# An eight-image wavelet attention and full attention kernel: the hand-written order of work on TensorE, ScalarE and VectorE is written anew

## The chip, the cores and the metric

The kernel runs on one core of one Trainium2 chip. A core has five engines that each work through their own list of instructions in order: PE (TensorE, matrix products), DVE (VectorE), ACT (ScalarE), POOL (GpSimd) and SP (SyncE, here the issuer of DMAs). They meet only at semaphores. The metric is the device time of one launch in microseconds (us), of which the median of several runs is given.

## The reference

`x` is 8 images of 128 channels by 64x64 points, float32. Two blocks follow each other. Cut to what matters:

```python
# block 0, on each image
x1, x2, x3, x4 = x[:, :, 0::2, 0::2], x[:, :, 1::2, 0::2], x[:, :, 0::2, 1::2], x[:, :, 1::2, 1::2]
ll = (x1 + x2 + x3 + x4) * 0.5                    # 128 channels, 1024 points; lh, hl, hh alike: "high"
q, k, v = heads(conv1x1(ll, qkv_w))               # 8 heads of 16; q and k of unit length
attn = q @ k.T * 16 ** -0.5                       # 1024 x 1024 for each head
attn = where(attn in top 512 of its row, attn, -1e9)
ll_out = group_norm(conv1x1(softmax(attn) @ v, proj_w))
y = silu(group_norm(depthwise3x3(high)))          # 384 channels
high = high + alpha * group_norm(conv1x1(y, pw_w))
out = x + 0.1 * inverse_wavelet(ll + ll_out, high)
out = out + 0.1 * group_norm(conv1x1(gelu(group_norm(conv1x1(out, w1))), w2))
# block 1, on each image
q, k, v = Wq @ out, Wk @ out, Wv @ out            # q and k of 16 dimensions, 4096 points
out = out + gamma * (Wo @ (softmax(q.T @ k) @ v)) # 4096 x 4096, no mask
```

## The kernel before

Block 0 of image b and block 1 of image b-1 run beside each other. The program is a chain of two kinds of stages, each present on every engine:

- `slots(b, l0, l1)` holds eight **heads**. Head h of image b (sparse attention over 1024 points) is fused with chunk h-1 of image b-1 (512 of the 4096 queries of the full attention). Image 0 has no partner and runs `alone()`; after image 7 a last `slots(8, ...)` has chunks only. `first()` starts a fused stage, `search(h)` is the repeated part, `closing()` finishes the last head.
- `between(f, n, fin, opn)`, called a **boundary** here, finishes image f (projection, high bands, inverse wavelet, the feed-forward part with its gelu, then q, k and v of block 1) and opens image n (its q, k, v and the first scores). There are seven boundaries that do both, one before image 0 that only opens and one after image 7 that only finishes. Boundaries and fused stages of images 1 to 6 are one loop; image 7 is written out behind it.

In a **head** the sparse half goes: `score` (PE, L446), `evict` (ACT, L1175), counts against trial thresholds that narrow each row's 512th value (`count` on ACT, L1183; `update` on DVE, L1701), the exact search by sorted eights (`apart`, `flip`, `eight` L1760, `match`, `middle`, `threshold` L1836 to L1843, all DVE), the threshold's way back to rows (PE `turn` L490, ACT `turned` L1217, a DMA, PE `score_t` half by half L514), `half_e` (ACT exponential, L1235), `half_m` (DVE mask, L1857), `weigh` (PE, L524), `head_out` and `sums` (DVE, L1910 to L1921). The full half goes: 32 `maxima` (PE product L548, DVE row maximum L1928), `parts` (DVE, L1935 to L1939), `maxrow` (PE L555, ACT L1251, a DMA), 16 times `l1_score` (PE L566), `l1_exp` (ACT L1243) and `l1_weigh` (PE L582), then `l1_norm` (DVE), `l1_turn` (PE L594) and `l1_out` (DVE L1960). In `closing()` DVE also has `mix` (L1870 to L1885) and `base` (L1895), which make the wavelet bands of the next image, and POOL works on the same image's planes.

In a **boundary** DVE has 18 `taps` of the depthwise 3x3 (L2420, L2423), the statistics of each group norm (`ffn1` L2346, `conv` L2436, `ffn2` L2353, `points` L2446), the adds (`add0` L2339, `add2` L2361, `part1` L2368 and L2371); ACT has the evictions of `ffn1` (L1441), `gelu` (L1449), `ffn2` (L1455), `silu` (L1537), `points` (L1546), `norm2` (L1462), `part0` (L1518), `qk1` (L1468), `part1` (L1475, L1478), `values1` (L1484); PE has `qk0` L1007, `ffn1`, `ffn2`, `points` L1072, `qk1` L976, `values1` L990 and the first eight scores of the next image (`score0`, L446). Two of its products leave the core and come back by DMA: the normalised q and k of block 0, once `part0` has written the last of them (SP stores them, L286, and loads three heads, L279; `score0(0)` waits for the first), and q and k of block 1 once `part1` is done (SP stores them, L406, and loads QP and KP, L410; `maxima(0, 0)` of the next stage waits for the last).

The order on PE, ACT and DVE is nothing but the order in which these calls are written. There is no scheduler. Each call waits on semaphores for its inputs and for its buffer, and what is written behind it on the same engine waits with it.

## Time and profile before

| what | value |
|---|---|
| median of 3 runs | 5672.72 us (5660.11 to 5675.16) |
| span of the profiled execution | 5667.7 us, 92692 instructions |
| PE busy | 4766.2 us (84%), x30180 |
| DVE busy | 4618.9 us (81%), x9087 |
| ACT busy | 4256.4 us (75%), x6779 |
| POOL busy | 250.6 us (4%), x125 |
| TensorE clock granted, mean | 0.912 of full speed |

The profile follows one execution, whose span is 5667.7 us; that is 5.0 us below the median of the runs. In the page's view of 40 slices the three engines read 8 or 9 tenths in most slices, with a dip at every boundary (some 663 us apart), lower digits in image 0 and, on DVE and ACT, in the last chunks. A row of the timeline gives start, duration, engine, line, operation, tile names, shapes and a count; square brackets hold the engine's idle time just before, and what ended it. No engine is busy throughout, so the reader has to ask at each place which engine's work or which DMA the others wait for.

### The profile page before, as it was taken

How to read it: one execution, taken by the hardware profiler on the slowest of the kernel's cores; microseconds unless marked ns; L12 is line 12 of the kernel's file. 1: busy time of each engine (PE TensorE's matmuls, PEld its weight loads, DVE VectorE, ACT ScalarE, POOL GpSimd, SP SyncE). 2: the span in 40 equal slices, each digit the busy share in tenths (PEclk: the TensorE clock that was granted, in tenths of full speed). 3: DMA queues.
4: the chain of work that ended last, by engine and by line, in shares of the span. 5: the costliest groups of instructions: out<-in, count | busy, mean ns of one | idle time of the engine just before them, and what ended most of it. 6: DMA issues, size and time to landing. Idle time of an engine off the chain costs nothing.

```text
span 5667.7 us, 92692 instructions
## 1 busy us (share of the span) xinstructions
PE 4766.2 (84%) x30180; PEld 3123.3 (55%) x30180; DVE 4618.9 (81%) x9087; ACT 4256.4 (75%) x6779; POOL 250.6 (4%) x125
## 2 busy tenths in 40 slices
PE   4444899988999889988999889998899889997799
PEld 2001366654666456663666546664466636664588
DVE  4887799987999789986999879997799879996553
ACT  3883699948998499966999489884899669994333
POOL 2001000010000200010000100002000100000000
PEclk7555799998999989998999989999899989998899
DMA  1001200012001110012000120011100120001100
GB/s 68 7 11 50 74 15 16 15 56 76 16 20 43 59 43 18 16 61 74 15 15 13 58 76 16 20 43 50 51 16 18 59 75 15 15 13 43 36 12 16
DMA packets 104805, 199.97 MB, mean 35 GB/s; under 512 B 36632, under 2 KB 41656, under 8 KB 100184
## 3 DMA queue, kind: packets, MB, share of 16 engines
q1 hardware_dynamic: 104280, 193.56, 11.1%
q8 instruction: 257, 4.21, 0.3%
q14 instruction: 268, 2.20, 0.1%
HBM read 110.61 MB, written 82.05 MB: 34 GB/s over the span
## 4 chain that ended last, share of the span: by engine, by line
PE 41%; DVE 23%; ACT 15%; issue 14%; SPq 3%; DMA 3%; DVEq 0%; ACTq 0%; POOL 0%; POOLq 0%
PE PS L582 16%; ACT work L1183 7%; PE PS L548 5%; DVE M L1760 4%; DVE MX L1928 4%; PE PS L566 4%; ACT work L1243 3%; DVE work L1751 3%; PE PS L514 3%; PE PS L524 3%; DVE work L1743 2%; PE PS L1057 2%; ACT arena L1175 2%; DVE arena L1857 2%; DMA work<-TPT 1%
## 5 line engine op out<-in xcount | busy, mean ns | idle before, releaser
L582 PEld LDWEIGHTS PS<-V,work 128*128 128x128 f32 x16384 | 2106.7, 193 | 155.8 <-issue 7.0
L582 PE MATMUL PS<-V,work 128*128 128x129 f32 x16384 | 2125.2, 277 | 2.5 <-ACT work L1243 1.2
L1183 ACT ACTIVATE work<-arena,T 128x1024 bf16<-128x1024 f32 x1504 | 1725.8, 1150 | 22.7 <-DVE T L1671 18.8
L1928 DVE TENSOR_REDUCE MX<-PS 128x1 f32<-128x512 f32 x2048 | 1399.3, 687 | 249.6 <-PE PS L548 233.9
L1243 ACT ACTIVATE work<-PS 128x1024 f32<-128x1024 f32 x1024 | 1046.8, 1024 | 334.0 <-PE PS L566 332.3
L548 PE MATMUL PS<-KP,QP 96*128 96x512 bf16 x2048 | 845.5, 414 | 137.3 <-DVE MX L1928 95.3
L566 PE MATMUL PS<-QP,KP 99*128 99x512 bf16 x2048 | 624.6, 387 | 77.5 <-ACT work L1243 54.2
L1175 ACT ACTIVATE arena<-PS 128x1024 f32<-128x1024 f32 x512 | 523.2, 1022 | 216.7 <-PE PS L446 209.5
L1857 DVE SCALAR_TENSOR_TENSOR arena<-PS,work 128x512 f32<-128x512 f32 x896 | 606.2, 684 | 67.3 <-ACT work L1235 65.3
L1760 DVE MAX8 M<-work 128x8 f32<-128x512 f32 x1024 | 648.4, 682 | 1.0
L1235 ACT ACTIVATE work<-PS 128x512 f32<-128x512 f32 x896 | 530.8, 601 | 119.9 <-PE PS L514 116.1
L548 PEld LDWEIGHTS PS<-KP,QP 96*128 96x128 bf16 x2048 | 200.5, 98 | 543.8 <-DVE MX L1928 419.1
L446 PE MATMUL PS<-work 96*128 96x512 bf16 x1024 | 350.5, 428 | 175.2 <-ACT arena L1175 167.2
L514 PE MATMUL PS<-work 99*128 99x512 bf16 x896 | 337.3, 388 | 93.7 <-DVE arena L1857 54.2
L1743 DVE TENSOR_SCALAR work<-arena,T 128x1024 f32<-128x1024 f32 x512 | 378.4, 745 | 2.3
L1751 DVE TENSOR_SCALAR work<-work,FL 128x1024 uint32<-128x1024 uint32 x512 | 375.9, 747 | 1.0
L524 PE MATMUL PS<-arena,VT 128*17 128x256 f32 x4096 | 321.4, 411 | 10.0 <-DVE arena L1849 5.8
L566 PEld LDWEIGHTS PS<-QP,KP 99*128 99x128 bf16 x2048 | 185.0, 99 | 222.6 <-ACT work L1243 126.5
L1183 ACT ACTIVATION_READ_ACCUMULATOR work<-arena,T 128x1 f32 x1504 | 302.9, 201 | 0.0
L446 PEld LDWEIGHTS PS<-work 96*128 96x128 bf16 x1024 | 80.4, 102 | 329.9 <-ACT arena L1175 272.2
L514 PEld LDWEIGHTS PS<-work 99*128 99x128 bf16 x896 | 83.2, 98 | 222.1 <-DVE arena L1857 127.0
L2614 POOL TENSOR_TENSOR work<-work 128x1024 f32<-128x1024 f32 x8 | 22.5, 2814 | 3509.9 <-DMA work<-in_x 3509.9
(193 smaller groups left out, 4160.8 us busy)
## 6 DMA issues: line engine op xcount, KB each, us to landing
scr<-work SPq DMA_DIRECT2D x96, 256.0 KB
work<-scr SPq DMA_DIRECT2D x128, 192.0 KB, 2.8
work<-in_x SPq DMA_DIRECT2D x16, 1024.0 KB, 7.7
arena<-in_x SPq DMA_DIRECT2D x8, 2048.0 KB, 9.9
scrX<-arena SPq DMA_DIRECT2D x8, 2048.0 KB, 14.2
XR<-scrX SPq DMA_DIRECT2D x64, 256.0 KB, 2.8
out<-YO SPq DMA_DIRECT2D x64, 256.0 KB, 2.0
scrL<-work SPq DMA_DIRECT2D x24, 512.0 KB, 2.6
```

Source lines behind the costliest of these rows:

```text
L514: mm(PS[:, c, :], kp(h)[0:KA, 128 * mt:128 * mt + 128], qp(h)[0:KA, 512 * c:512 * c + 512], start=True, stop=True).then_inc(s["st" if c el ...
L548: mm(PS[:, maxbank(c, k, l0), :], QP1[0:KS, c * 512 + 128 * i:c * 512 + 128 * i + 128], KP1[0:KS, 512 * w:512 * w + 512], start=True, stop ...
L566: last = mm(PS[:, pairbanks(k, l0) + t, :], KP1[0:KA, 128 * mt:128 * mt + 128], QP1[0:KA, j * 512:j * 512 + 512], start=True, stop=True)
L582: last = mm(PS[:, 5 + i // 2, 136 * (i % 2):136 * (i % 2) + 129], P1[:, (16 * j + k) % 3, t, 128 * i:128 * i + 128], V1[:, mt, :], start=( ...
L1175: A(scores(h, i), bank2(0), ACT.Copy, scale=0.25, accum_out=SUM[:, h % 2, i:i + 1]).then_inc(s["eva"], 1)
L1183: A(junk[:, m % 2, :], scores(h, i), ACT.Sign, scale=-1.0, bias=T[:, h % 2, i:i + 1], accum_out=CA[:, h % 2, i:i + 1]).then_inc(s["ca"], 1)
L1235: A(JA[:, mt % 2, 512 * c:512 * c + 512], PS[:, c, :], ACT.Exp, scale=0.25).then_inc(s["e" if c else "eh"], 1)
L1243: A(P1[:, (16 * j + k) % 3, :, :].rearrange("p t n -> p (t n)"), PS[:, u:u + 2, :].rearrange("p a n -> p (a n)"), ACT.Exp, scale=0.25).the ...
L1751: cp.did(V.tensor_scalar(JDu[:, c, :], JDu[:, c, :], FL[:, h % 2, i:i + 1].bitcast(u32), None, ALU.bitwise_xor))
L1760: cp.did(V.max(M8[:, i, a, :], JD[:, c, 512 * a:512 * a + 512]))
L1857: V.scalar_tensor_tensor(scores(h, mt)[:, 512 * c:512 * c + 512], PS[:, c, :], 0.0, JA[:, mt % 2, 512 * c:512 * c + 512], ALU.is_ge, ALU.m ...
L1928: V.reduce_max(MX[:, c % 2, i, w:w + 1], PS[:, maxbank(c, k, l0), :], AX.X).then_inc(s["mr"], 1)
```

## The change

Every list of calls in `slots`, in its `alone()` and `closing()` parts and in `between` is written in another order, on PE, ACT and DVE. SP's and POOL's lists stay. No call is added, removed (one `mix(h, 3)` that did nothing for those heads is gone) or moved to another engine, and the functions that are called are the same. The diff has over a thousand lines; these are from it.

The boundary on PE and on ACT, and two pieces of the fused stage (the first from PE's tail of a head, the second from `closing()` on DVE):

```diff
@@ between, PE
                 points(0, 1)
+                ungroup(4)
                 points(1, 0)
-                group(4)
+                score0(0)
                 points(1, 1)
-                ungroup(4)
+                score0(1)
+                score0(2)
+                qk1()
+                score0(3)
                 points(2, 0)
                 points(2, 1)
-                qk1()
-                score0(0)
+                score0(4)
                 values1(0)
                 values1(1)
...
@@ between, ACT
                 points(0, 0)
+                norm2(0)
                 points(0, 1)
+                norm2(1)
+                evict0(0)
+                norm2(2)
+                norm2(3)
+                evict0(1)
                 points(1, 0)
-                norm2(0)
-                norm2(1)
-                norm2(2)
+                evict0(2)
                 points(1, 1)
-                norm2(3)
+                qk1()
+                evict0(3)
+                part1(0)
+                count0(0)
+                count0(1)
                 points(2, 0)
-                qk1()
-                part1(0)
                 part1(1)
...
@@ between, DVE
                 add0(3)
-                taps(1, 4)
-                taps(2, 5)
+                taps(2, 6)
+                taps(1, 6)
+                taps(2, 7)
+                taps(1, 7)
+                taps(2, 8)
+                taps(1, 8)
+                ffn1(4)
...
@@ slots, closing, DVE
-                    head_out(NH - 2)
-                    mix(NH - 1, "a")
                     flip(NH - 1, 7)
                     eight(NH - 1, 7)
                     match(NH - 1)
                     middle(NH - 1)
+                    threshold(NH - 1)
+                    head_out(NH - 2)
+                    mix(NH - 1, "a")
                     mix(NH - 1, "s")
-                    threshold(NH - 1)
```

Instruction order at three places follows. The line numbers of the changed kernel are lower than those of the kernel before: by 6 on PE and ACT, by 13 in DVE's boundary.

**First place: the boundary into image 7, where q and k of block 1 and the first scores are made.** PE before (L1072 is `points`, L976 `qk1`, L446 `score0`, L990 `values1`; in each row x counts products):

```order
L1072 MATMUL PS<-work,w_pw 128x512 x3
L946 MATMUL PS<-GG,indT 128x2
L1072 MATMUL PS<-work,w_pw 128x512 x6
L976 MATMUL PS<-arena,w_qk 32x512 x8
L446 MATMUL PS<-work 128x512 x2
L990 MATMUL PS<-w_vo,arena 128x128 x12
L446 MATMUL PS<-work 128x512 x6
```

PE now (L1066, L970, L446, L984):

```order
L1066 MATMUL PS<-work,w_pw 128x512 x3
L446 MATMUL PS<-work 128x512 x2
L1066 MATMUL PS<-work,w_pw 128x512 x3
L446 MATMUL PS<-work 128x512 x4
L970 MATMUL PS<-arena,w_qk 32x512 x8
L446 MATMUL PS<-work 128x512 x2
L1066 MATMUL PS<-work,w_pw 128x512 x6
L446 MATMUL PS<-work 128x512 x2
L984 MATMUL PS<-w_vo,arena 128x128 x8
```

`score0(0)` has moved ahead of the last three pairs of `points` and of `qk1`. ACT at the same place, before (L1546 `points`, L1462 `norm2`, L1468 `qk1`, L1475 and L1478 `part1`, L1484 `values1`, L1175 `evict0`):

```order
L1546 ACTIVATE work<-PS 128x512 x3
L1462 ACTIVATE arena<-arena,SH,SC 128x1024 x3
L1546 ACTIVATE work<-PS 128x512
L1462 ACTIVATE arena<-arena,SH,SC 128x1024
L1546 ACTIVATE work<-PS 128x512
L1468 ACTIVATE arena<-PS,vecs 128x1024
L1475 ACTIVATE arena<-arena 128x1024
L1478 ACTIVATE arena<-arena 128x1024
L1484 ACTIVATE V<-PS 128x4x128 x2
L1175 ACTIVATE arena,SUM<-PS 128x1024
```

ACT now (L1540, L1456, L1462, L1469, L1169; L1177 is a count):

```order
L1456 ACTIVATE arena<-arena,SH,SC 128x1024
L1169 ACTIVATE arena,SUM<-PS 128x1024
L1456 ACTIVATE arena<-arena,SH,SC 128x1024 x2
L1169 ACTIVATE arena,SUM<-PS 128x1024
L1540 ACTIVATE work<-PS 128x512
L1169 ACTIVATE arena,SUM<-PS 128x1024
L1540 ACTIVATE work<-PS 128x512
L1462 ACTIVATE arena<-PS,vecs 128x1024
L1169 ACTIVATE arena,SUM<-PS 128x1024
L1469 ACTIVATE arena<-arena 128x1024
L1177 ACTIVATE work,CA<-arena,T 128x1024 x2
```

`evict0(0)` now stands between the second and the third `norm2`, and three further evictions of scores stand ahead of `part1`.

**Second place: the same boundary, earlier, ACT from its gelus to the last part that `part0` writes.** Before (L1449 `gelu`, L1455 `ffn2`, L1518 `part0`, L1527 `conv`, L1537 `silu`):

```order
L1449 ACTIVATE arena<-arena,SH,SC 128x1024 x3
L1455 ACTIVATE arena<-PS 128x512
L1518 ACTIVATE work<-work 128x1024
L1455 ACTIVATE arena<-PS 128x512
L1527 ACTIVATE work<-PS 128x512
L1455 ACTIVATE arena<-PS 128x512
L1537 ACT_TABLE_LOAD
L1537 ACTIVATE work<-work,SHH,SCH 128x1024 x2
L1455 ACTIVATE arena<-PS 128x512 x2
L1537 ACTIVATE work<-work,SHH,SCH 128x1024
L1518 ACTIVATE work<-work 128x1024
```

Now (L1443, L1449, L1512, L1531):

```order
L1512 ACTIVATE work<-work 128x1024
L1531 ACT_TABLE_LOAD
L1531 ACTIVATE work<-work,SHH,SCH 128x1024
L1449 ACTIVATE arena<-PS 128x512
L1531 ACTIVATE work<-work,SHH,SCH 128x1024
L1449 ACTIVATE arena<-PS 128x512
L1443 ACT_TABLE_LOAD
L1443 ACTIVATE arena<-arena,SH,SC 128x1024 x2
L1449 ACTIVATE arena<-PS 128x512
L1512 ACTIVATE work<-work 128x1024
L1449 ACTIVATE arena<-PS 128x512
L1531 ACT_TABLE_LOAD
```

Two silus stand ahead of the last two gelus, so that ACT changes its function table to silu, back to gelu and to silu again.

**Third place: ACT at the seam between two fused heads.** Before (L1235 `half_e`, L1183 `count`, L1251 `maxrow`, L1175 `evict`, L1243 `l1_exp`):

```order
L1183 ACTIVATE work,CA<-arena,T 128x1024
L1235 ACTIVATE work<-PS 128x512
L1183 ACTIVATE work,CA<-arena,T 128x1024
L1235 ACTIVATE work<-PS 128x512
L1251 ACTIVATE MPT<-PS 12x128
L1175 ACTIVATE arena,SUM<-PS 128x1024
L1243 ACTIVATE work<-PS 128x1024
L1175 ACTIVATE arena,SUM<-PS 128x1024
```

Now (L1229, L1177, L1245, L1169, L1237):

```order
L1177 ACTIVATE work,CA<-arena,T 128x1024
L1229 ACTIVATE work<-PS 128x512
L1177 ACTIVATE work,CA<-arena,T 128x1024 x3
L1245 ACTIVATE MPT<-PS 12x128
L1169 ACTIVATE arena,SUM<-PS 128x1024 x2
L1237 ACTIVATE work<-PS 128x1024
L1169 ACTIVATE arena,SUM<-PS 128x1024
L1237 ACTIVATE work<-PS 128x1024
```

Three counts in a row now follow the last `half_e` of a head, and two evictions come before the first exponential of the next chunk.

## Rows read from the trace of the kernel before

**Rows 1.** Windows: five fused heads; a boundary up to its first gelu. Columns as printed:

```profile
core 0: us, PE busy (x) PEld busy (x) DVE busy (x) ACT busy (x) POOL busy (x), PEclk, DMA share, GB/s
1429.18:1748.01 318.83, 293.03 (x2142) 208.92 (x2141) 295.44 (x611) 295.35 (x491) 0.00 (x0) 1.00 0.06 17
1881.02:1929.83 48.81, 46.13 (x140) 22.93 (x140) 40.58 (x74) 17.68 (x28) 4.93 (x3) 0.92 0.02 4
```

**Rows 2.** Timeline, PE: first product of two boundaries (columns: start, duration, [idle before]).

```profile
1881.02 2.07 PE L1007 MATMUL PS<-work,w_qkv 128*128 128x512 f32 x2 [4.29 <-issue]
...
2542.01 1.12 PE L1007 MATMUL PS<-work,w_qkv 128*128 128x512 f32 x2 [2.73 <-issue]
```

**Rows 3.** Timeline, DVE from the threshold to the first mask, one fused head.

```profile
1527.59 0.17 DVE L1840 TENSOR_SCALAR TP<-TF 128x8 bf16<-128x8 f32 x1 [1.19 <-issue]
...
1528.21 0.17 DVE L1843 TENSOR_TENSOR TP<-TR,TP 128x8 bf16<-128x8 f32 x1
...
1529.48 0.69 DVE L1928 TENSOR_REDUCE MX<-PS 128x1 f32<-128x512 f32 x1 [0.48 <-PE PS L548]
...
1530.66 0.69 DVE L1928 TENSOR_REDUCE MX<-PS 128x1 f32<-128x512 f32 x1 [0.42 <-PE PS L548]
...
1533.39 0.69 DVE L1928 TENSOR_REDUCE MX<-PS 128x1 f32<-128x512 f32 x1 [0.86 <-PE PS L548]
1534.00 0.68 DVE L1857 SCALAR_TENSOR_TENSOR arena<-PS,work 128x512 f32<-128x512 f32 x1
```

**Rows 4.** Timeline, ACT at the seam between two fused heads.

```profile
1557.94 0.25 ACT L1251 ACTIVATE MPT<-PS 12x128 bf16<-12x128 f32 x1
1560.89 1.02 ACT L1175 ACTIVATE arena<-PS 128x1024 f32<-128x1024 f32 x1 [2.70 <-PE PS L446]
```

**Rows 5.** Timeline, PE at the same seam.

```profile
1558.82 1.49 PE L524 MATMUL PS<-arena,VT 128*17 128x256 f32 x24
```

**Rows 6.** Timeline, DVE in `closing()`: `mix`, and `base` later in the same stage.

```profile
1832.86 1.22 DVE L1870 TENSOR_TENSOR arena<-arena 128x1024 f32<-128x1024 f32 x1
...
1844.64 1.23 DVE L1895 SCALAR_TENSOR_TENSOR arena<-arena 128x1024 f32<-128x1024 f32 x1
...
1851.79 3.54 DVE L1895 SCALAR_TENSOR_TENSOR arena<-arena 128x1024 f32<-128x1024 f32 x1
```

**Rows 7.** Timeline, DVE in the boundary that begins at 1881.02 us.

```profile
1886.47 1.23 DVE L2287 TENSOR_TENSOR arena<-arena 128x1024 f32<-128x1024 f32 x1 [1.57 <-DMA arena<-scrD]
1887.61 2.48 DVE L2423 SCALAR_TENSOR_TENSOR work<-PAD,w_dw,work 128x1024 f32<-128x1024 f32 x2
1893.10 1.30 DVE L2293 BATCH_NORM_STATS2 BN<-PS 128x6 f32<-128x512 f32 x2 [3.01 <-PE PS L922]
```

**Rows 8.** Timeline, ACT in that boundary, from its first gelu.

```profile
1929.83 1.24 ACT L1449 ACTIVATE arena<-arena,SH,SC 128x1024 f32<-128x1024 f32 x1 [6.16 <-DVE SH L2331]
...
1942.00 1.06 ACT L1518 ACTIVATE work<-work 128x1024 bf16<-128x1024 f32 x1 [1.56 <-DVE work L2398]
...
1944.54 1.28 ACT L1537 ACT_TABLE_LOAD   x1
1945.83 2.37 ACT L1537 ACTIVATE work<-work,SHH,SCH 128x1024 f32<-128x1024 f32 x2
...
1950.20 1.04 ACT L1518 ACTIVATE work<-work 128x1024 bf16<-128x1024 f32 x1
```

**Rows 9.** Timeline, PE in that boundary, up to the first `maxima` of the next stage.

```profile
1970.33 1.94 PE L976 MATMUL PS<-arena,w_qk 128*32 128x512 f32 x16
1975.20 1.03 PE L446 MATMUL PS<-work 96*128 96x512 bf16 x2 [2.93 <-DMA work<-scr]
...
2000.62 0.59 PE L548 MATMUL PS<-KP,QP 96*128 96x512 bf16 x2 [0.57 <-ACT V L1484]
```

**Rows 10.** Timeline, DVE in that boundary: the last step of `part1`.

```profile
1976.95 1.23 DVE L2371 TENSOR_TENSOR arena<-arena 128x1024 bf16<-128x1024 f32 x1 [0.26 <-ACT arena L1478]
```

**Rows 11.** Chain of waits, boundary behind image 7 (start, us, what): last step of `part1`.

```profile
5269.07 1.24 DVE arena L2371
```

**Rows 12.** Timeline, PE at the end of the same boundary: first `maxima`.

```profile
5288.58 1.01 PE L548 MATMUL PS<-KP,QP 96*128 96x512 bf16 x2 [13.08 <-DMA KP<-scr]
```

More of the change, by code:

```diff
@@ L1567, in between @@
                 ffn1(2)
+                conv(0, 0)
+                qk0(3)
                 ffn1(3)
                 ffn1(4)
+                square(3)
                 ffn1(5)
@@ L1572, in between @@
                 ffn1(7)
-                conv(0, 0)
+                conv(0, 1)
                 ffn1(8)
@@ L1972, in first @@
                     maxima(0, 7)
+                    update(0, 0, 0)
                     maxima(0, 8)
@@ L1989, in first @@
                     maxima(0, 22)
+                    update(0, 1, 0)
                     maxima(0, 23)
@@ L2053, in search @@
+                    maxima(h + 1, 6)
                     apart(h, 7)
-                    maxima(h + 1, 6)
-                    eight(h, 4)
                     maxima(h + 1, 7)
                     apart(h, 6)
-                    flip(h, 7)
                     maxima(h + 1, 8)
                     flip(h, 6)
+                    maxima(h + 1, 9)
+                    flip(h, 7)
                     centre(h + 1, 1)
-                    maxima(h + 1, 9)
-                    eight(h, 6)
+                    update(h + 1, 0, 0)
@@ L2064, in search @@
                     maxima(h + 1, 10)
                     eight(h, 7)
-                    update(h + 1, 0, 0)
                     maxima(h + 1, 11)
+                    eight(h, 6)
+                    maxima(h + 1, 12)
                     match(h)
-                    maxima(h + 1, 12)
+                    maxima(h + 1, 13)
                     middle(h)
-                    maxima(h + 1, 13)
                     threshold(h)
                     maxima(h + 1, 14)
+                    update(h + 1, 0, 1)
@@ L2074, in search @@
+                    head_out(h - 1)
                     maxima(h + 1, 15)
-                    update(h + 1, 0, 1)
                     maxima(h + 1, 16)
-                    head_out(h - 1)
+                    maxima(h + 1, 17)
                     update(h + 1, 1, 0)
-                    maxima(h + 1, 17)
                     maxima(h + 1, 18)
                     half_m(h, 0, 0)
+                    half_m(h, 0, 1)
                     maxima(h + 1, 19)
-                    half_m(h, 0, 1)
+                    half_m(h, 1, 0)
@@ L2192, in alone @@
                         apart(h, 2)
+                        mix(h - 1, 3)
                         mask(h - 1, 4)
@@ L2471, in between @@
                 add0(3)
-                taps(1, 4)
-                taps(2, 5)
+                taps(2, 6)
[5 more added lines that the diff above has]
+                ffn1(4)
+                ffn1(1)
+                ffn1(2)
+                conv(0, 1)
+                ffn1(7)
+                conv(1, 0)
+                ffn1(0)
+                ffn1(5)
+                ffn1(3)
+                ffn1(8)
@@ L2491, in between @@
                 ffn1(15)
[L2492 removed]
                 moments(3)
+                conv(1, 1)
                 variance(3)
[L2495 to L2505 removed]
                 conv(2, 0)
                 conv(2, 1)
+                normal(0)
@@ L2508, in between @@
+                scales(3)
                 moments(1)
+                normal(1)
                 variance(1)
-                normal(1)
+                part0(1, 0)
                 scales(1)
-                ffn2(1)
                 normal(2)
                 normal(3)
-                part0(1, 0)
                 ffn2(0)
+                part0(2, 0)
+                ffn2(1)
+                ffn2(3)
+                ffn2(2)
                 part0(1, 1)
-                part0(2, 0)
+                ffn2(5)
@@ L2536, in between @@
+                scales(4)
+                points(0, 1)
+                add2(0)
+                add2(1)
+                points(1, 0)
                 add2(2)
                 add2(3)
+                points(1, 1)
+                centre0(0)
+                part1(1)
+                points(2, 0)
                 points(2, 1)
-                part1(1)
+                part1(2)
                 moments(2)
-                part1(2)
-                centre0(0)
                 variance(2)
```

576 lines of the change are left out of this document (261 added, 315 removed).

## The prediction, made before the changed kernel was run

> **What bounds the kernel now.** I read the view of windows over five fused heads first. They take 318.83 us, 63.8 each, and PE, DVE and ACT are busy 58.6, 59.1 and 59.1 us of it, at the full granted clock, 2.4 GHz [rows 1]. The reader is to see that three engines are nearly level and that about 4.7 us of a head is idle on each. There are 49 such heads (seven images, and the eighth of each is the closing one). Then the timeline of DVE around the threshold: from it to the first mask 5.8 us pass, in which PE, ACT and a DMA carry the threshold back, and DVE waits 0.48, 0.42 and 0.86 us there, beside 1.19 us for a register [rows 3]. The timelines at the seam of two heads show ACT idle for 2.70 us until the first score of the next head, which PE makes behind 24 products of `weigh` [rows 4, 5]. Last comes the boundary. An image takes 661.0 us [rows 2], and I count inside it from its first product, t0 = 1881.02. The first gelu is at t0 + 48.8 and the last `part0` that the first stores wait for ends at t0 + 70.2 [rows 8]. `score0(0)` starts at t0 + 94.2 on a DMA, behind which PE has waited only 2.93 us, since `points` and `qk1` came first, and the first `maxima` is at t0 + 119.6 [rows 9]. Before that product DVE has almost nothing to do. So the boundary is a chain through two round trips to memory, and what starts each round trip sets its length.
>
> **The boundary, seven times.** Three edits change the chain.
>
> First, the taps. Ahead of the scale of the gelu's norm DVE now has four more taps at 1.24 us (half of the pair's 2.48), five more statistics of `conv` and one `normal`, both near the 0.65 us of one statistic in the row of two (1.30) [rows 7]: 5.0 + 3.9 = 8.9 us. DVE has 8.2 us idle up to there [rows 1]; three of the taps come where it waits 1.57 and 3.01 us [rows 7], and I let the waits swallow 4.7 in all. So the first gelu comes 4.2 us later, at t0 + 53.0. If all is swallowed the cost is 0, and 8.9 if nothing is.
>
> Second, ACT from the first gelu to the end of that `part0`, 21.4 us before [rows 8]. Two short evictions (about 0.5 each), a further one and a silu (half of 2.37) leave this stretch, one `part0` (1.04) and one table load (1.28) enter it, and the wait of 1.56 is partly gone [rows 8]: 21.4 - 2.7 + 2.3 - 1.2 = 19.8. That puts `part0` at t0 + 72.8, 2.6 later, and with the same 24.0 us of stores and loads behind it [rows 8, 9] `score0(0)` starts at t0 + 96.8, with 94.2 and 99 as bounds.
>
> Third, and this decides, what is queued behind `score0(0)`. On PE the last three pairs of `points` and `qk1` now stand behind it, on ACT the last two `norm2`. All these were ready earlier and used to fill the time of the DMA. PE was at `score0(0)` at t0 + 91.3 [rows 9]; without `qk1` (1.94) and its wait for the last pairs of `points` it should be there near t0 + 86, my estimate, and wait 9 to 11 us, not 2.93. From t0 + 96.8: the score 1.0, its eviction 1.0 [rows 4, 9], an accumulator read 0.2, two `norm2` of 1.2 (a silu's length at the same shape, rows 8) to t0 + 101.4, and `qk1` 1.94 us at full clock [rows 9]. Before, `qk1`'s end to the end of the last `part1` step took 1972.27 to 1978.18, 5.9 us [rows 9, 10]. Now an eviction, two counts and a `points` eviction stand inside, some 4 us of which 1.2 lie beside the DVE step: 2.8 more. That makes t0 + 112.0; I take 112.5, as PE after a long wait is not at once at 2.4 GHz, and twice the 1.94 us for `qk1` would give 114. Then the second round trip. In the boundary behind image 7, with nothing beside it, it is 5288.58 less 5270.31, 18.3 us [rows 11, 12]. So the first `maxima` comes at t0 + 130.8 and not at t0 + 119.6, where it waited for `values1` on ACT [rows 9]; the DMA becomes what is late. Of the 11.2 us, 1.2 come back, as `eight(h, 0)` now lies before `parts` in the first head's queue, and 0.5 goes to `update(0, 0, 0)`, which waits behind five more `maxima` while counts on ACT wait for it. I take 10.5 per boundary, 73.5 in all. Bounds: with `score0(0)` at t0 + 94.2, full clock and the evictions hidden, about 4; with all late and the half clock, 14. So 28 to 98.
>
> The image's three table loads become five; the trace has a load at 1.28 us, with the next activation 0.01 us behind it [rows 8]. One of the two lies before the `part0` above and is counted, the other beside waits of ACT and free. The Trainium skill ("ScalarE: Activation LUTs", What ACT_TABLE_LOAD costs) gives 1.28 us for the load and a further 1.38 us of drain, and advises to group activations by table set, which this order breaks. The trace shows no drain of that size around the load. With the page's 2.66 us the one load on the chain would cost 1.4 us more, 10 us over seven boundaries.
>
> **The fused heads, 49 times.** At the seam PE makes the next head's score before three blocks of `weigh`, and ACT has three counts to do while it waits, so most of ACT's 2.70 us [rows 4] goes. But it is ACT's wait, and DVE is as full as ACT. DVE's own idle 4.7 us [rows 1] hold 1.19 for the register, which stays, and 1.76 between threshold and mask [rows 3]; there both orders have the same five `maxima`, `head_out` and updates, and the way of the threshold through PE, ACT and DMA is not shorter, so what a wait loses there the next one gets. What can be won is the rest, 1.7 us. A head gives that much if all of it was order, nothing if the next engine takes its place, and could lose 0.5 as two halves of PE's products now stand ahead of others. I take a quarter, 0.45, since three engines are level and freeing one moves the wait to the next: 22 us, between 83 won and 25 lost.
>
> **The closing head, seven times.** Two mixes of 1.22 us [rows 6] and `head_out`, which is about 0.4, pass from before the threshold to behind it, where DVE waits anyway: the threshold is 2.8 us earlier. Against it seven `mix` and `base` now lie between the masks, and one `base` there took 3.54 us where another took 1.23 [rows 6], 2.3 more. I take 2 us won, 14 in all, between 3.5 won and 1 lost each. The slow `base` ran while POOL worked on the planes. The Trainium skill ("GPSIMD Engine Reference", Specifications) says POOL and VectorE share their way to SBUF, with contention for VectorE instructions that have two SBUF inputs; if every one of the three bases inside were hit, the closing would be 5 us longer than I count, 35 in all.
>
> **Image 0 and the ends.** Eight heads of it are reordered in the same way with DVE and ACT less full: 0.25 won each, 2 us, between 8 won and 4 lost. The last chunks keep their order. The opening and the closing boundary count as nothing, being one each.
>
> **Sum.** Against the profiled execution: 73.5 - 22 - 14 - 2 = +35.5, so 5667.7 + 35.5 = 5703.2, and with the 5.0 us between that span and the median of the runs 5708. All bounds together reach from 88 us less to 134 more.
>
> **Rivals.**
> - *The seam pays.* Place: the wait of 2.70 us and DVE's 1.7 us of idle behind it. It decides once a head wins more than 1.5 us: 49 x 1.5 = 74, with closing and image 0 more than 0.3% below before. For it: every engine's list was changed at once, so the wait needs not move. Against it: DVE's 59.1 busy of 63.8 and the way of the threshold. With 1.7 us a head: 73.5 - 83 - 14 - 2 = -26, 5647; with the boundary at its low bound too, 5602.
> - *Balance.* The boundary loses 7 us, since counts and evictions that are done while QP and KP load shorten the first head, and heads win 0.8: 49 - 39 - 14 - 2 = -6, 5667. For it: ACT has work of the next stage in that gap already. Against: DVE has none.
> - *The boundary loses more.* Half clock, 1.2 GHz, after the long wait, and `points` and `values1` on it as well, 14 us each: 98 - 22 - 14 - 2 = +60, 5733. For it: the PE clock of the stretch is 0.92 and not 1 [rows 1].
> - *The moved scores do not wait.* If the stores land by the time PE comes, the stall is that of before; this is the low bound of 28: 28 - 22 - 14 - 2 = -10, 5663. Against it: 24.0 us from `part0` to the score [rows 8, 9].
>
> **How the numbers follow.** A measurement of this kernel can tell about 0.3%, 17 us, from no change. Chances: my forecast, 10.5 per boundary, 0.40; the boundary loses more, 0.15; balance or scores that don't wait, 0.20; the seam pays, alone or with a cheap boundary, 0.25. That is slower 0.55, the same 0.20, faster 0.25. The forecast's own range is 5690 to 5730. For 8 in 10 I go from 5635, under the seam's 5647, to 5755, above the 5733.
>
> **What would show it.** In the changed profile: the first gelu near t0 + 53; the first score row of a boundary with 9 to 11 us of idle before it, ended by the DMA; the first `maxima` near t0 + 131 and ended by the DMA of KP, not by `values1`; five table loads a boundary. In the heads: no 2.70 us at the first eviction, a period of 63.2 to 63.5. In the closing: the threshold 2.8 us earlier. I am wrong if the first `maxima` stays under t0 + 124, or if a head falls below 62.3.

## The result, and the profile after

The changed kernel takes 5722.09 us (median of 4 runs, 5719.01 to 5725.58); the kernel before took 5666.41 us beside it. The ratio is 1.0101, with a 95% interval of 1.0085 to 1.0117: about 57 us slower. The forecast was 5708 us, slower. The profiled execution went from 5667.7 us to 5718.3 us, 50.6 us more, and what follows accounts for that. In what follows before and after are the two kernels' traces. DVE's line numbers in the fused stages are lower by 6 too.

Page of after, section 1, which has the same work on the same engines (busy us, share of the span and instructions of each engine; ACT has 14 instructions more, all of them table loads):

```profile
PE 4830.7 (84%) x30180; PEld 3123.2 (55%) x30180; DVE 4588.4 (80%) x9087; ACT 4271.1 (75%) x6793; POOL 261.7 (5%) x125
```

**The fused heads.** Windows of after, five steady heads, and then a boundary up to its first gelu (us, busy PE, PEld, DVE, ACT, POOL, granted clock, DMA share, GB/s), answering to [rows 1]:

```profile
1436.69:1750.38 313.69, 297.12 (x2141) 206.75 (x2140) 292.50 (x611) 295.20 (x491) 0.00 (x0) 1.00 0.06 17
1885.03:1937.80 52.77, 46.24 (x149) 24.53 (x148) 47.56 (x83) 18.14 (x30) 3.96 (x3) 0.92 0.01 3
```

A steady head takes 62.7 us and not 63.8: 1.0 us less, where I took 0.45. DVE's idle is now 4.2 us of it instead of 4.7, and the same 611 instructions keep DVE busy for 58.5 us a head instead of 59.1; PE's work, which the trace models, is 0.8 more. The timeline of ACT and PE at the seam, against [rows 4, 5]:

```profile
1563.82 0.25 ACT L1245 ACTIVATE MPT<-PS 12x128 bf16<-12x128 f32 x1
1563.97 1.00 ACT L1169 ACTIVATE arena<-PS 128x1024 f32<-128x1024 f32 x1
1564.88 0.19 ACT L1169 ACTIVATION_READ_ACCUMULATOR arena<-PS 128x1 f32 x1
1566.23 1.02 ACT L1169 ACTIVATE arena<-PS 128x1024 f32<-128x1024 f32 x1 [1.17 <-PE PS L446]
1567.16 0.20 ACT L1169 ACTIVATION_READ_ACCUMULATOR arena<-PS 128x1 f32 x1
1567.80 1.02 ACT L1237 ACTIVATE work<-PS 128x1024 f32<-128x1024 f32 x1 [0.44 <-PE PS L566]
```

```profile
1562.65 0.61 PE L446 MATMUL PS<-work 96*128 96x512 bf16 x2
1563.19 1.49 PE L524 MATMUL PS<-arena,VT 128*17 128x256 f32 x24
```

The score stands before the 24 products of `weigh`, and the 2.70 us in front of the first eviction are gone; 1.17 and 0.44 us have come up behind it. Between threshold and mask it is as [rows 3] have it, on DVE:

```profile
1532.62 0.17 DVE L1837 TENSOR_TENSOR TP<-TR,TP 128x8 bf16<-128x8 f32 x1
...
1535.07 0.69 DVE L1922 TENSOR_REDUCE MX<-PS 128x1 f32<-128x512 f32 x1 [0.48 <-PE PS L548]
1536.24 0.69 DVE L1922 TENSOR_REDUCE MX<-PS 128x1 f32<-128x512 f32 x1 [0.48 <-PE PS L548]
1536.85 0.15 DVE L1695 SCALAR_TENSOR_TENSOR T<-CA,T 128x4 f32<-128x4 f32 x1
1537.57 0.69 DVE L1922 TENSOR_REDUCE MX<-PS 128x1 f32<-128x512 f32 x1 [0.57 <-PE PS L548]
1538.18 1.29 DVE L1851 SCALAR_TENSOR_TENSOR arena<-PS,work 128x512 f32<-128x512 f32 x2
```

From the threshold to the first mask pass 5.6 us with three waits of 1.5 us together; before it was 5.8 and 1.8.

**The closing head**, timeline of DVE, against [rows 6]:

```profile
1840.12 0.17 DVE L1837 TENSOR_TENSOR TP<-TR,TP 128x8 bf16<-128x8 f32 x1
...
1849.94 0.20 DVE L1915 RECIPROCAL ODR<-OD 128x8 f32<-128x8 f32 x1 [5.66 <-DMA scrO<-OT]
1850.06 1.27 DVE L1851 SCALAR_TENSOR_TENSOR arena<-PS,work 128x512 f32<-128x512 f32 x2
...
1859.05 3.85 DVE L1889 SCALAR_TENSOR_TENSOR arena<-arena 128x1024 f32<-128x1024 f32 x1
```

From the threshold to the first mask are 9.9 us here, and 6.15 in the closing heads of before. `sums` (L1915) of the head before now stands ahead of the first mask, and it waits 5.66 us for a DMA.

**The boundary.** ACT in after, against [rows 8], with the two additional loads:

```profile
1937.80 3.50 ACT L1443 ACTIVATE arena<-arena,SH,SC 128x1024 f32<-128x1024 f32 x3 [7.05 <-DVE SH L2318]
...
1948.97 1.28 ACT L1531 ACT_TABLE_LOAD   x1
...
1953.62 1.28 ACT L1443 ACT_TABLE_LOAD   x1
...
1957.67 1.04 ACT L1512 ACTIVATE work<-work 128x1024 bf16<-128x1024 f32 x1
...
1959.22 1.28 ACT L1531 ACT_TABLE_LOAD   x1
...
1981.69 1.02 ACT L1169 ACTIVATE arena<-PS 128x1024 f32<-128x1024 f32 x1 [8.84 <-PE PS L446]
```

PE in after, against [rows 2, 9], and the last `part1` step on DVE against [rows 10]:

```profile
1888.44 1.28 PE L1001 MATMUL PS<-work,w_qkv 128*128 128x512 f32 x2
...
1969.31 2.84 PE L1066 MATMUL PS<-work,w_pw 128*128 128x512 f32 x6
1980.62 1.03 PE L446 MATMUL PS<-work 96*128 96x512 bf16 x2 [8.47 <-DMA work<-scr]
1981.45 4.27 PE L1066 MATMUL PS<-work,w_pw 128*128 128x512 f32 x6
1985.56 0.60 PE L446 MATMUL PS<-work 96*128 96x512 bf16 x2
1987.36 0.60 PE L446 MATMUL PS<-work 96*128 96x512 bf16 x2 [1.21 <-ACT arena L1169]
1987.89 1.94 PE L970 MATMUL PS<-arena,w_qk 128*32 128x512 f32 x16
...
2016.27 1.03 PE L548 MATMUL PS<-KP,QP 96*128 96x512 bf16 x2 [9.62 <-DMA KP<-scr]
```

```profile
1996.72 1.23 DVE L2358 TENSOR_TENSOR arena<-arena 128x1024 bf16<-128x1024 f32 x1 [0.45 <-ACT arena L1472]
```

The picture is the one forecast. PE stands 8.47 us before the moved score, waiting for the DMA; `qk1` starts 7.3 us behind that score and not 4.9 us ahead of it; the first `maxima` waits for the KP load, not for `values1`. From the last `part1` step's end (1997.95) to it are 18.3 us, the 18.3 us of [rows 11, 12]. Between the moved score and `qk1` stand one `points`, two more scores and a wait of 1.21 us for the eviction of the first of these two. The same six rows of `points` take 2.84 us ahead of PE's wait and 4.27 behind it: the granted clock is 0.50 of full speed from 1980.62 to 1984.5 and 1.00 again from 1985.

The table shows where the 50.6 us lie. Its marks are the starts of `maxrow` (PE) and of the first `maxima`, and the end of the last `head_out` of an image (DVE), in all stages of both traces:

| stretch | before | after | times | us in all |
|---|---|---|---|---|
| head 1 to 6 of an image, mean period | 63.89 | 62.73 | 35 | -40.6 |
| first period of an image | 64.19 | 65.69 | 7 | +10.5 |
| last period, into the closing head | 65.34 | 63.60 | 7 | -12.2 |
| last `maxrow` to last `head_out` | 64.91 | 63.26 | 7 | -11.6 |
| from there to the first `maxima`, boundary that opens and finishes | 121.4 | 137.3 | 6 | +95.2 |
| the same behind image 7 | 103.3 | 104.6 | 1 | +1.3 |
| first `maxima` to first `maxrow` | 26.77 | 28.03 | 6 | +7.6 |
| start to the first `maxrow` (opening, image 0, first full boundary) | 699.0 | 699.1 | 1 | +0.1 |

The last row holds a boundary 8.9 us longer (128.3 and 137.2), 1.0 us more from the first `maxima` to `maxrow`, an image 0 that is 7 us shorter, and an opening that is 3 us shorter. The rows add up to 50.3; the rest lies behind the last `maxrow`.

### The profile page after: what moved, and what is told of

Read it like the earlier page. It is cut to its first block, busy times and chain, and to the rows that moved or that the text cites. A ratio compares the mean times of both kernels' runs of the same rounds, so it can differ in the third digit from the quotient of the medians.

```text
span 5718.3 us, 92706 instructions
## 1 busy us (share of the span) xinstructions
PE 4830.7 (84%) x30180; PEld 3123.2 (55%) x30180; DVE 4588.4 (80%) x9087; ACT 4271.1 (75%) x6793; POOL 261.7 (5%) x125
## 4 chain that ended last, share of the span: by engine, by line
PE 35%; DVE 34%; issue 13%; ACT 9%; DMA 4%; SPq 4%; DVEq 1%; POOL 0%; ACTq 0%; POOLq 0%
PE PS L582 15%; DVE MX L1922 8%; DVE M L1754 5%; PE PS L548 5%; PE PS L566 3%; ACT work L1177 3%; DVE work L1737 3%; DVE work L1745 3%; PE PS L524 2%; DVE arena L1851 2%; PE PS L514 2%; DVE work L2410 2%; ACT work L1237 2%; SPq L286 1%; PE PS L446 1%
## 5 line engine op out<-in xcount | busy, mean ns | idle before, releaser
L582 PE MATMUL PS<-V,work 128*128 128x129 f32 x16384 | 2149.6, 278 | 1.3 <-DVE ON L1944 0.6
L1177 ACT ACTIVATE work<-arena,T 128x1024 bf16<-128x1024 f32 x1504 | 1713.0, 1143 | 60.3 <-DVE T L1695 60.1
L1237 ACT ACTIVATE work<-PS 128x1024 f32<-128x1024 f32 x1024 | 1040.7, 1018 | 335.6 <-PE PS L566 324.7
L1169 ACT ACTIVATE arena<-PS 128x1024 f32<-128x1024 f32 x512 | 524.8, 1025 | 169.8 <-PE PS L446 165.1
L1229 ACT ACTIVATE work<-PS 128x512 f32<-128x512 f32 x896 | 511.7, 593 | 176.0 <-PE PS L514 169.7
L446 PE MATMUL PS<-work 96*128 96x512 bf16 x1024 | 350.2, 427 | 134.6 <-ACT arena L1169 72.4
L566 PEld LDWEIGHTS PS<-QP,KP 99*128 99x128 bf16 x2048 | 173.4, 98 | 219.0 <-ACT work L1237 129.1
L1177 ACT ACTIVATION_READ_ACCUMULATOR work<-arena,T 128x1 f32 x1504 | 293.0, 195 | 0.0
L446 PEld LDWEIGHTS PS<-work 96*128 96x128 bf16 x1024 | 75.7, 101 | 287.8 <-ACT arena L1169 174.9
L524 PEld LDWEIGHTS PS<-arena,VT 128*17 128x17 f32 x4096 | 87.0, 98 | 189.4 <-issue 140.9
## 6 DMA issues: line engine op xcount, KB each, us to landing
scrL<-work SPq DMA_DIRECT2D x24, 512.0 KB, 10.3
```

What stands on the lines that cost most here:

```text
L566: last = mm(PS[:, pairbanks(k, l0) + t, :], KP1[0:KA, 128 * mt:128 * mt + 128], QP1[0:KA, j * 512:j * 512 + 512], start=True, stop=True)
L582: last = mm(PS[:, 5 + i // 2, 136 * (i % 2):136 * (i % 2) + 129], P1[:, (16 * j + k) % 3, t, 128 * i:128 * i + 128], V1[:, mt, :], start=( ...
L1169: A(scores(h, i), bank2(0), ACT.Copy, scale=0.25, accum_out=SUM[:, h % 2, i:i + 1]).then_inc(s["eva"], 1)
L1177: A(junk[:, m % 2, :], scores(h, i), ACT.Sign, scale=-1.0, bias=T[:, h % 2, i:i + 1], accum_out=CA[:, h % 2, i:i + 1]).then_inc(s["ca"], 1)
L1237: A(P1[:, (16 * j + k) % 3, :, :].rearrange("p t n -> p (t n)"), PS[:, u:u + 2, :].rearrange("p a n -> p (a n)"), ACT.Exp, scale=0.25).the ...
```

## The experiments

Times are medians; a ratio is to the kernel before, run beside it on the same chip, with its 95% interval. "Boundary" in the readings is the stretch from the last `head_out` to the first `maxima`, mean of six, 121.4 us before; single boundaries of before differ by up to 6.5 us (116.8 to 123.3), so a difference of one or two us in such a mean is weak evidence.

**1. The parts one by one.** Each takes the changed lists of one part and leaves all other lists as before: e1 `between`, e2 the heads, e3 `closing()`, e4 all but `between`. The edits are those of the diff above, cut by function.

> The kernel before with the changed order in the boundaries alone (PE, ACT and DVE lists of `between`); heads, closing heads and image 0 as before. Theory A (the boundary carries the whole loss): from the last `maxrow` of an image to the first of the next, 214 us before, it takes 226 to 230 us, so the run is 80 to 105 us longer than the kernel before. Rival B (closing heads carry a good part, since masks and wavelet sums run into GpSimd's work there): 220 us or less, the run 20 to 50 us longer.

Measured: 5758.04 us, 1.0162 (1.0142 to 1.0182). Boundary 134.7 us. From the last `maxrow` of an image to the first of the next are 226.4 us, 213.1 before. Theory A: the boundary costs 13.3 us each, seven times 93, and alone it is slower than the whole change.

> The kernel before with the changed order in the fused heads alone (`first`, `search` and the per-head lists of `slots`). Theory A: the period of a steady head falls from 63.77 to about 62.8 us, and the first of an image rises from 64.4 to about 65.6, so the run is 35 to 45 us shorter. Rival B (the gain of the heads is borrowed from what the boundary or the closing head hands over): the heads stay at 63.5 or more and the run within 15 us of the kernel before.

Measured: 5651.64 us, 0.9967 (0.9956 to 0.9978). Steady period 62.76, first of an image 65.72 (64.19 before), first `maxima` to `maxrow` 27.85. The heads fell as expected, but the run is 19 us shorter by the ratio and not 35 to 45: the first head gives back 1.5 us in its period and 1.1 before its `maxrow` in each image.

> The kernel before with the changed order in the closing heads alone. Theory A: the threshold comes 3 us earlier and the last mask at most 1 us, since two more wavelet sums fall into the time in which GpSimd works and the `sums` ahead of the first mask waits for a DMA: the run within 10 us of the kernel before. Rival B (the earlier threshold is kept): 15 to 25 us shorter. Rival C (the closing is what loses): 15 us or more longer.

Measured: 5741.57 us, 1.0119 (1.0100 to 1.0138): rival C, and a miss of mine. The closing head itself is 62.9 us, 2 shorter; but the last period before it rose from 65.3 to 72.4 us, seven times 7.1. PE in that period, with old head lists and new closing lists:

```profile
1813.15 0.39 PE L514 MATMUL PS<-work 99*128 99x512 bf16 x1 [2.23 <-DVE arena L1857]
...
1816.24 0.61 PE L514 MATMUL PS<-work 99*128 99x512 bf16 x1 [2.04 <-DVE arena L1857]
```

The new closing lists go on from where the new head lists leave off on each engine. Behind the old ones PE waits for DVE's masks, as these rows show; that the mismatch of the lists is the whole of the 7.1 us is my reading, since e4 has the same closing lists behind new head lists and 63.7 us in that period. The run says what a mismatch costs, and little about the closing itself.

> The changed kernel with the boundaries in the order of the kernel before: heads, closing and image 0 new, boundary old. Theory A (parts add up): e2 plus e3 and 0 to 10 us from image 0, so 35 to 55 us shorter than the kernel before, 90 or more shorter than the changed kernel. Rival B (the new heads need the new boundary, whose queues hand over another state): no shorter than the kernel before.

Measured: 5640.73 us, 0.9947 (0.9930 to 0.9965), 28 us shorter than before and 81 shorter than the changed kernel. The new heads don't need the new boundary. The gain is under the 35 expected against the kernel before and under the 90 against the changed one, and the parts don't simply add up: e2 and e3 would give a loss.

**2. What in the boundary costs.** e5 moves one score:

```diff
@@ between, PE
                 ungroup(4)
+                score0(0)
                 points(2, 0)
                 points(2, 1)
                 qk1()
-                score0(0)
@@ between, ACT
                 norm2(1)
+                evict0(0)
                 norm2(2)
...
                 values1(1)
-                evict0(0)
```

> The kernel before with one edit in its boundaries: on PE `score0(0)` stands behind `ungroup(4)`, ahead of `points(2, 0)`, `points(2, 1)` and `qk1`; on ACT `evict0(0)` stands behind `norm2(1)`, ahead of `norm2(2)`. Theory A (what is queued behind the moved score is what costs): `qk1` starts 5 us or more behind `score0(0)` and not 3 us ahead of it, the last `part1` step is 9 to 13 us later, the first `maxima` 7 to 10 us later, ended by the KP load: the run 50 to 70 us longer. Rival B (the taps, the table loads and the later gelu cost): within 15 us of the kernel before. Rival C (the wait is hidden behind `values1`, which ended the wait of the first `maxima` before): `qk1` later but the first `maxima` less than 4 us later, the run at most 30 us longer.

Measured: 5745.92 us, 1.0140 (1.0121 to 1.0159), 79 us longer, more than any of the three theories said. Boundary 135.5 us. PE:

```profile
1997.46 1.04 PE L446 MATMUL PS<-work 96*128 96x512 bf16 x2 [11.57 <-DMA work<-scr]
1998.29 6.57 PE L1072 MATMUL PS<-work,w_pw 128*128 128x512 f32 x12
2006.47 1.95 PE L976 MATMUL PS<-arena,w_qk 128*32 128x512 f32 x16 [1.61 <-DVE arena L2361]
```

PE has 11.57 us with nothing to do in front of a product that the DMA is late for, and does afterwards what it could have done in them. Moving this one score, with its eviction, lengthens the boundary by 14.1 us, as much as all of `between` does in e1 (13.3). One part of theory A missed: the first `maxima` is not ended by the KP load. It starts 20.4 us behind the last `part1` step (mean of six), with at most 0.6 us of idle, behind scores and `values1` that PE still has to do. e12 splits the edit, and moves the score on PE alone:

> The kernel before with the moved `score0(0)` on PE alone; ACT keeps `evict0(0)` behind the first two `values1`. In e5, where both moved, `qk1` on PE began 9 us behind `score0(0)`, and before it began 3 us ahead of it. Theory A (both queues cost: PE's products behind the score, and on ACT the last two `norm2` behind its eviction): `qk1` begins 6 to 8 us behind `score0(0)`, and the run is 45 to 70 us longer than the kernel before, less than e5's 80. Rival B (PE's queue alone is what costs): as e5, 75 to 85 us. Rival C (ACT's queue is what costs): under 25 us.

Measured: 5757.42 us, 1.0169 (1.0152 to 1.0186). Boundary 135.0 us. PE:

```profile
2007.23 1.04 PE L446 MATMUL PS<-work 96*128 96x512 bf16 x2 [11.68 <-DMA work<-scr]
2008.06 6.47 PE L1072 MATMUL PS<-work,w_pw 128*128 128x512 f32 x12
2016.14 1.95 PE L976 MATMUL PS<-arena,w_qk 128*32 128x512 f32 x16 [1.61 <-DVE arena L2361]
```

Rival B in kind, and its size a little over (97 us against the 75 to 85 named). PE's queue alone costs all of it. `qk1` starts 9.8 us behind the score in both (means of six), so what stands on ACT behind the eviction adds nothing here: PE's twelve rows of `points` (6.5 us), and the wait of 1.61 us for `add2` behind a `points` statistic in DVE's list, are later than the two `norm2`. The changed kernel isn't quite this. There `points(1, 1)` and two more scores stand between the moved score and `qk1`, and the two `points` calls of e5 stand behind `qk1`, which starts 7.5 us behind the moved score. So e5 and e12 show the mechanism, and e7 below its size in the changed kernel.

e6 and e7 cut the boundary in two at `points`, on PE, ACT and DVE: the first part changed with the second as before, on the kernel before (e6); and the second part back in the old order on the changed kernel (e7). In both `group(4)`, `ungroup(4)` and the `norm2` keep their changed places, so that each stands behind what it waits for.

```diff
@@ between, PE (e7 against the changed kernel)
                 points(1, 0)
-                score0(0)
                 points(1, 1)
-                score0(1)
-                score0(2)
-                qk1()
-                score0(3)
                 points(2, 0)
                 points(2, 1)
-                score0(4)
+                qk1()
+                score0(0)
                 values1(0)
...
```

> The kernel before with the first part of its boundaries (all up to `points`) in the changed order, and the part behind it in the order of the kernel before, save that `group(4)`, `ungroup(4)` and `norm2` keep the places of the changed order. Theory A (tail decides): first gelu 1 to 3 us later, five table loads, the first `maxima` within 4 us: the run within 20 us of the kernel before. Rival B (front decides): 50 us longer or more.

Measured: 5704.65 us, 1.0071 (1.0054 to 1.0089): between the theories. Boundary 127.7 us, 6.3 more: the first part is worth 38 us, twice what I gave it at most.

> The changed kernel with the second part of its boundaries back in the order of the kernel before: `points` and `qk1` ahead of `score0(0)` on PE, all `norm2`, `qk1` and `part1` ahead of `evict0(0)` on ACT. Theory A: the boundary falls back by 9 to 13 us each and the run is 60 to 90 us shorter than the changed kernel, some 5630 to 5660 us. Rival B (front, closing or table loads carry the loss): less than 30 us shorter.

Measured: 5670.06 us, 1.0010 (1.0000 to 1.0019), 52 us shorter than the changed kernel. Boundary 130.4 and not 137.3 us. Theory A by mechanism, its size below what was named (7 us each, not 9 to 13, and 52 us in all, not 60 to 90). With the second part back, the changed kernel equals the kernel before within 0.3%. What is left, 9 us a boundary over before, stands ahead of the score: the first gelu comes 8.0 us later behind the last `head_out` (58.5 and 50.5, means of six).

e9 takes e6 and puts two gelus ahead of two silus:

```diff
@@ between, ACT (against e6)
                 ffn2(1)
+                gelu(6)
+                gelu(7)
                 part0(1, 0)
                 silu(0)
                 ffn2(2)
                 silu(1)
                 ffn2(3)
-                gelu(6)
-                gelu(7)
```

> The version of e6 (first part of the boundary in the changed order) with the last two gelus put ahead of the two silus on ACT, so that a boundary has three table loads again and not five. Theory A (the later gelu, from the taps and statistics ahead of it, is what the first part costs; of the loads one lies on the chain): the run 5 to 12 us shorter than e6, so still some 27 to 33 us longer than the kernel before. Rival B (the loads are the cost): within 10 us of the kernel before. Rival C (nothing of it: the gelus then delay part0): within 4 us of e6 or longer.

Measured: 5690.63 us, 1.0034 (1.0019 to 1.0049), 14 us shorter than e6 by the medians and some 20 by the ratios, over theory A's 5 to 12. The boundary is 124.8 us. Two loads and the order around them are thus worth 2 to 3 us a boundary: the last `part0` ends 2.5 us earlier (mean of six), and two loads are 2.57 us. The other 3.4 us over before stay and belong to the taps and statistics ahead of the gelus, or to the changes in PE's and ACT's early lists, which no run here separates.

**3. Closing, image 0, first head.**

> The kernel before with the changed order in the fused heads and in image 0; closing heads and boundaries old. Theory A (the new closing heads are worth nothing or less, image 0's part is worth some 9 us): 25 to 32 us shorter than the kernel before, and not slower than the version with the new closing (e4). Rival B (closing is what made e4 faster than e2): no faster than e2, 17 to 20 us shorter.

Measured: 5629.17 us, 0.9944 (0.9928 to 0.9960), 37 us shorter by the medians, 32 by the ratio. Image 0 ends 8.5 us earlier than in e2. The interval and e4's cover nearly the same range, so with new heads in front the new closing is worth nothing that can be told: the closing head is 1.2 us shorter in e4, and its boundary 5.3 us longer.

e10 is e4 with one call of the closing moved on DVE:

```diff
@@ slots, closing, DVE (against e4)
                     mix(NH - 1, 0)
-                    sums(NH - 2)
                     half_m(NH - 1, 0, 0)
...
                     half_m(NH - 1, 4, 0)
+                    sums(NH - 2)
                     half_m(NH - 1, 4, 1)
```

> Heads, image 0 and closing heads in the changed order, boundaries old (as e4), and in the closing head on DVE `sums` back behind the eighth mask instead of ahead of the first, where it waited 5.66 us for a DMA. Theory A (that wait throws away the earlier threshold): the first mask 1 to 2 us earlier, the closing head 1 to 3 us shorter, the run 7 to 20 us shorter than e4 and the fastest so far, about 5620 us. Rival B (the masks wait for ACT and PE and for GpSimd's neighbourhood in any case): within 5 us of e4 (5641 us).

Measured: 5611.19 us, 0.9897 (0.9880 to 0.9913). That is 30 us shorter than e4, where theory A had 7 to 20, 58 shorter than the kernel before and 111 shorter than the changed kernel. DVE in e4's closing and then in e10's:

```profile
1819.69 0.17 DVE L1837 TENSOR_TENSOR TP<-TR,TP 128x8 bf16<-128x8 f32 x1
...
1829.35 0.20 DVE L1915 RECIPROCAL ODR<-OD 128x8 f32<-128x8 f32 x1 [5.51 <-DMA scrO<-OT]
1829.47 1.27 DVE L1851 SCALAR_TENSOR_TENSOR arena<-PS,work 128x512 f32<-128x512 f32 x2
```

```profile
1816.96 0.17 DVE L1837 TENSOR_TENSOR TP<-TR,TP 128x8 bf16<-128x8 f32 x1
...
1821.99 1.29 DVE L1851 SCALAR_TENSOR_TENSOR arena<-PS,work 128x512 f32<-128x512 f32 x2 [0.88 <-ACT work L1229]
...
1837.14 0.19 DVE L1915 RECIPROCAL ODR<-OD 128x8 f32<-128x8 f32 x1
```

From the threshold to the first mask are 5.0 us and not 9.8. The closing head takes 59.1 us, 3.4 less than in e4 and 5.8 less than before. `sums` doesn't wait at all where it stands now.

> The version of e8 with the list of the first 30 maxima of a stage on DVE as before: `update(0, 0, 0)` behind three maxima and not behind eight, the other updates likewise earlier. Theory A (the later update costs ACT a wait in the first head, as the prediction has it at 0.5 us per image): 2 to 6 us shorter than e8. Rival B (the first head is bound by the 32 maxima on DVE): within 2 us, no difference that can be told; the first head's 1.3 us more come from `eight` ahead of `parts`.

Measured: 5633.54 us, 0.9938 (0.9921 to 0.9954), against 0.9944 of e8: rival B. The first `maxima` to `maxrow` stays at 27.9 us. The place of the updates costs nothing that can be told; `eight` ahead of `parts` is 1.28 us of DVE, and the trace of e8 has it there (2003.06, with `parts` behind it at 2004.96). That it makes up the 1.1 us is inferred from this; no run moved it alone.

## Why the prediction was right, and where its terms were off

*Direction and chain.* Slower by the boundary, through PE's in-order queue in front of a DMA: shown by e5, e12 and e7. The steps forecast for the boundary were a score with 9 to 11 us of idle before it (8.5 to 8.8 in the changed kernel, 8.6 to 10.3 in e1), the first `maxima` ended by the KP load, and 18.3 us for the second round trip (17.7 to 18.3 in the seven boundaries, 18.3 in the one shown). The first `maxima` was put at t0 + 130.8 and came, counted from `qk0` at 1888.44, at 127.8. The changed order has a `conv` product ahead of `qk0`, so that t0 itself is 3.4 us later than the stage's first product: from 1885.03 it is 131.2. That this fits 130.8 so well is luck of the mark: counted from the end of the last `head_out`, this boundary went from 123.3 to 137.3 us, 14.0 more where the forecast had 11.2.

*Size of the boundary.* Forecast was a stretch 11.2 us longer, of which 0.7 come back, so 10.5 each. e1 has 13.3 each. Counted from the last `head_out` and as means of six, its score comes 2.9 us later (forecast 2.6), the stretch from the score to the end of `part1` is 17.8 us (forecast 15.7), and the second round trip 18.1 (18.3). So the term that was mis-sized is what stands behind the score. I had `qk1` 4.6 us behind it, after its own eviction and two `norm2` on ACT. It starts 7.7 us behind it in e1 and 7.5 in the changed kernel, since PE's list has one `points`, two further scores and their wait for an eviction in between, and the `points` runs at half the clock for most of its 4.27 us. Mis-sized too is the time that I let come back: 1.2 us for `eight` ahead of `parts`, where in fact the stretch from the first `maxima` to `maxrow` is 1.3 longer, and -0.5 for the update, which is 0 (e11). In the changed kernel the boundary is 15.9 longer, of which e8 against e4 puts up to 5 on what the closing head hands over later (120.7 and 126.0, from two profiles).

*Where the cost behind the score lies.* I put `points` and `qk1` on PE and two `norm2` on ACT behind the score, and let ACT's chain set the time. e12 says PE alone. The two `norm2` on ACT are hidden behind `points`; in the changed kernel they end at 1985.06, before PE is through with `points` and the next score.

*The first part.* Forecast: the first gelu 4.2 us later, the score 2.6. Counted from the last `head_out`, e1's six boundaries have 4.1 and 2.9 in the mean, so these two terms were right. The 24.0 us that I took from the first stores to the score were the longest of before's seven (the others have 21.8 to 22.6); the changed kernel has 21.9 to 22.2. e6 says that the first part alone is worth 5 to 6 us of a boundary, and e9 that 2 to 3 of it are the table loads and the order around them; I had one load on the chain and the other free. In the sum it was a part of the 10.5. The parts overlap: e5 alone 79 us, e6 alone 38, all of `between` (e1) 89. The drain of 1.4 us behind a table load that the Trainium skill has ("ScalarE: Activation LUTs", What ACT_TABLE_LOAD costs) is not there in after either: the load at 1948.97 ends at 1950.25 and the next activation in that trace begins at 1950.27. The Trainium skill's advice on the same page ("Table sets: the hidden batching unit") to group activations by table set fits e9, which is 14 us shorter than e6 with two loads fewer a boundary.

*The heads.* Forecast -22, as 49 times 0.45. e2 as a whole has -19 us, so the sum is right, but by luck, as two errors cancel: the steady period fell by 1.13 and not 0.45, and the first head of each image lost 2.6 that I didn't count. Of the 1.0 us between the windows shown, 0.44 is idle of DVE that went, which is what I had taken; the other 0.6 is busy time of DVE, which my sum held fixed. DVE's 1.19 us for the register and its waits between threshold and mask did stay (1.5 us for 1.8), as forecast.

*The closing head.* Forecast -14. The closing heads themselves are 11.6 us shorter in all (the table), but measured by e4 against e8 the new lists are worth about nothing, as the boundary behind them is longer. The failed step is "pass from before the threshold to behind it, where DVE waits anyway: the threshold is 2.8 us earlier", with the cost given as slow `base` rows alone. Counted from the last `maxrow`, the threshold is earlier by 3.8 to 5.4 us. But I read past `sums`, which was moved as well, ahead of the first mask, and there it waits for a DMA. That is the same fault as `score0(0)` in the boundary, and e10 shows it: the one call put back is worth 30 us. The groups of lines say it for all closings: `sums` in after, in e4, and in e10. Behind the second bar stands the idle time before it (38.2 us over 56 instructions in after, and none in e10):

```profile
L1915 DVE RECIPROCAL ODR<-OD 128x8 f32<-128x8 f32 x56 | 10.9, 194 | 38.2 <-DMA scrO<-OT 38.2
```

```profile
L1915 DVE RECIPROCAL ODR<-OD 128x8 f32<-128x8 f32 x56 | 10.9, 195 | 38.4 <-DMA scrO<-OT 38.4
```

```profile
L1915 DVE RECIPROCAL ODR<-OD 128x8 f32<-128x8 f32 x56 | 10.8, 192 | 0.0
```

The slow sums beside GpSimd are there too (3.85 us at 1859.05, and `mix` rows of 2.17), but e10 has such rows as well (a `base` of 3.28 us and `mix` rows of 2.6) and is the fastest, so they aren't what the closing lost. What they cost no run separates.

*Image 0.* Forecast -2, measured -7 from its first score to its last `head_out` (438.8 and 431.8 us), and another -3 for the opening, which I had put at nothing. I had expected 0.25 us from each head. The traces have 5.7 us more up to the first `head_out`, 1.5 less over the next six heads, and 11 less between the last two `head_out` (40.3 and 29.2 us), so nearly all of the gain is in its last head. Which call brings it no run separates.

*The sum.* Forecast +35.5 on the profiled execution, measured +50.6. By the stretches of the table and its last row, the boundaries cost 105 us and not 73.5 (93 by e1; the rest probably is what the closing head hands over), the heads with the way to the first `maxrow` gave 34 and not 22, the closing heads 12 and not 14, and opening and image 0 10 and not 2. So direction and cause were right by their mechanism, but that the time fell into the range is in part luck: 32 us too little on one side and some 18 on the other. The 5.0 us from span to median, taken from three runs, were 3.8 in the changed kernel.

## What to carry to other kernels

In a queue that is worked in order, an instruction that waits for a DMA belongs behind everything that is ready, however early its result would be welcome: moved ahead of some 9 us of ready work (`points` and `qk1` in e5) it cost 11 us of idle, seven times, and `sums` did the same in small. When every list is reordered at once, go through each list for the calls that wait for a DMA and ask what now stands behind them; that finds both faults here, and neither busy shares nor the number of instructions shows them. Lists that belong together have to be changed together, since new closing lists behind old head lists cost 7 us at each seam (e3). The three good parts (heads, image 0, and the closing with one call put back) give 5611 us with the old boundary, and that version beats both kernels.

## What the runs showed of the hardware that I had not expected

The two extra loads of the activation tables were priced at one on the chain, 1.28 us, and e9 gave 2 to 3 us a boundary back for both and the order around them. The second round trip hardly depends on what else runs: 18.3 us behind image 7 in before with nothing beside it, and 17.7 to 18.3 in the changed kernel's seven boundaries with scores and counts beside it.
